# Four-stage attention sequence: agreement sum and first feed-forward products as high and low parts, constants in the plan, new orders

## The chip, the cores and the metric

The kernel runs on 1 core of one Trainium2 chip. The metric is device microseconds of that core, from one launch. Four compute engines work side by side: PE (TensorE), ACT (ScalarE), DVE (VectorE) and POOL (GpSimd); SP (SyncE) issues the DMAs. Each engine works through its own list of instructions in order, and they meet only through semaphores.

## The reference, cut to what matters

128 sequences of 64 tokens with 128 features pass through four layers, each of which attends to (or is gated by) the same context. All is float32.

```python
# layer 0: attention with a causal mask, 16 heads of 8, then
x = layer_norm(query + attn_out, ln1_g, ln1_b)
ffn = jax.nn.relu(x @ W1 + b1) @ W2 + b2          # W1: 128 x 512, W2: 512 x 128
out = layer_norm(x + ffn, ln2_g, ln2_b)
...
# layer 1: attention, 16 heads of 8, then
x = x + attn_out
h = jax.nn.gelu(x @ W1 + b1, approximate=True)
x = x + (h @ W2 + b2)
...
# layer 2: a gate between text and pooled vision
agreement = jnp.sum(text_proj * vision_proj, axis=-1, keepdims=True)
...
    routing_weights = jax.nn.softmax(coupling, axis=1)
    gate = jax.nn.sigmoid(gate_pre)
    fused = text_feat + gate * weighted_vision
    coupling = coupling + agreement
...
# layer 3: RMS norm, attention with 16 heads of 64, + hidden_states
```

## The kernel before, in words

The 128 sequences are cut into 16 groups `g` of 8 (512 tokens). One group goes through some 127 steps on PE. A step has a kind and an index, as `h.1.0`: kind `h`, layer 1, first quarter. The kinds that matter here, in the order in which a group needs them:

- `xT`, `cT`: transposes of the loaded tokens and context. `q`, `k`, `v`: projections; `S`, `shift`, `PT`, `O`: scores, the row maximum added by a product, transposed probabilities, and their product with V; `o`: output projection. All once for each of layers 0 and 1.
- `lnF.n`: transposes of the normalised rows back to features on partitions. ACT's `ln_out.n` then writes `x1T[0]` or `x2T`.
- `h.l.j`: product of quarter `j` of `W1_l` (128 by 128) with 512 tokens. ACT applies relu (`relu.j`) or gelu, and `f.l.j` adds the second product. In layer 0 `h` reads `x1T[0]`, which ACT's `ln_out.0` writes; in layer 1 it reads `x2T`, which DVE's `attout.1` writes.
- `ag`: the sum over the 128 partitions of `agree_in` (written by DVE's `agree`), as a product with a matrix of ones. `gp`: the gate's projection. From `ag` on DVE and ACT go `amax`, `route`, `gate_pre`, `gate`, `vis_route`, `fuse`, and PE's `lnT.2` transposes the result.
- `k3.p`, `v3.b`, `q3.p` (8 each) and `S3`, `shift3`, `PT3`, `O3`, `out3`: layer 3.

A float32 product is shown in the trace as two matmul instructions, a transpose as one. The projections `k`, `v`, `k3`, `v3` and `q3` are done in another way, by `split_mm` (L757): each operand is the sum of a high part in `float32r` and a low part (the operand minus its high part), and three `float32r` products are added: high by high, high by low, low by high. The high part of the context is written by ACT (`c_high`), the low part by DVE (`c_low`).

```python
def split_mm(o, lhsT, rhs, start=True):
    mm(o, lhsT[0], rhs[0], start=start, stop=False)
    mm(o, lhsT[0], rhs[1], start=False, stop=False)
    return mm(o, lhsT[1], rhs[0], start=False)
```

The order on each of PE, ACT, DVE and POOL is a table written out beforehand (`PLANS`): each step has a number, `TURN` times the group is added to it, and all steps of an engine are sorted by the sum (`program`). There is one table each for the first, second, next to last and last group, and one for the 12 between. Steps of neighbouring groups are so interleaved: while layer 3 of group 7 runs, layers 0 and 1 of group 8 do. A second table (`BANKS`) gives each step one of the 8 PSUM banks. A step waits for its inputs by semaphore counts, and for the release of its bank.

Ahead of the steps stand constants: DVE builds the masks, ACT and DVE and POOL split the weights (`w_high`, `w_low`), PE multiplies the text weights (`text_weights`), and SP issues all loads. In the loop SP loads `x` and the context of group `g + 1` (256 KB each) as soon as their buffers are free, and stores group `g - 2`.

## Time and profile before

| | us |
|---|---|
| median of 3 runs (lowest, highest) | 1432.81 (1432.17, 1433.66) |
| the profiled execution's own time | 1430.12 |
| its span in the profile | 1428.6 |
| PE busy | 1381.6 (97%) |
| DVE busy | 1066.1 (75%) |
| ACT busy | 957.4 (67%) |
| POOL busy | 549.0 (38%) |

The span is the time from the first to the last instruction that the profile shows. A matmul's duration in the profile is from its start to its modelled end, and matmuls overlap, so what one costs PE is read as the distance from its start to the start of the next.

### The profile page before, as it was taken

Reading aid. Unit: us, or ns where it says so; the run is one execution under the profiler, and the core shown is the slowest. Engines: PE = TensorE matmul, PEld = TensorE weight load, DVE = VectorE, ACT = ScalarE, POOL = GpSimd, SP = SyncE. Lnnn points to the kernel's source line nnn. Section 1 sums busy time; section 2 is a strip of 40 time slices with the busy share of each in tenths; the row PEclk is TensorE's granted clock in tenths of the full one; section 3 lists DMA queues with packets and bytes.
Section 4 is the critical chain, followed back from the end, with each engine's and each line's share of the span. In section 5 each row is a group of like instructions: output and inputs, shape, how many; then the busy total and the mean of one; then the engine's idle time right before and its main releaser. Section 6 shows DMA issues by size and latency. Waiting matters only on the chain.

```text
span 1428.6 us, 49510 instructions
## 1 busy us (share of the span) xinstructions
PE 1381.6 (97%) x20683; PEld 1058.8 (74%) x20683; DVE 1066.1 (75%) x2651; ACT 957.4 (67%) x1879; POOL 549.0 (38%) x571
## 2 busy tenths in 40 slices
PE   6799999999999999999999999999999999999988
PEld 4467778687787777778777787777778677786756
DVE  7588778686786867678686786867778687786753
ACT  4367666686776767667676776757667576676756
POOL 4143625234252433535234262433535244262412
PEclk9999999999999999999999999999999999999999
DMA  4000000000000000000000000000000000000000
GB/s 151 1 17 3 17 9 4 23 3 17 9 18 8 3 24 2 17 9 3 24 3 17 9 18 9 3 25 2 17 9 2 24 17 2 9 3 9 3 8 10
DMA packets 27802, 20.07 MB, mean 14 GB/s; under 512 B 1088, under 2 KB 27200, under 8 KB 27328
## 3 DMA queue, kind: packets, MB, share of 16 engines
q1 hardware_dynamic: 27584, 16.90, 4.0%
q8 instruction: 169, 2.77, 0.8%
q14 instruction: 49, 0.40, 0.1%
HBM read 12.70 MB, written 4.19 MB: 12 GB/s over the span
## 4 chain that ended last, share of the span: by engine, by line
PE 90%; DVE 5%; issue 2%; ACT 2%; POOL 1%; DMA 0%; SPq 0%; DVEq 0%; ACTq 0%; POOLq 0%
PE bank L755 75%; PE bank L764 15%; DVE negmax L1337 1%; DVE negmax L1489 1%; DVE sums L1495 1%; POOL prob L1195 0%; ACT probT L1074 0%; POOL rstd L1202 0%; DVE z L1406 0%; DVE stats L1391 0%; ACT prob L1142 0%; DMA vec<-in_vectors 0%; ACT prob L1067 0%; DVE sums L1342 0%; DVE half_ctx L1356 0%
## 5 line engine op out<-in xcount | busy, mean ns | idle before, releaser
L1195 POOL TENSOR_TENSOR prob<-prob,rinv 128x512 f32<-128x512 f32 x256 | 266.8, 1063 | 276.2 <-DVE rinv L1344 276.1
L1342 DVE TENSOR_REDUCE sums<-prob 128x8 f32<-128x512 f32 x256 | 169.7, 663 | 88.6 <-ACT prob L1067 88.0
L764 PE MATMUL bank<-cst,prob 128*128 128x128 f32 x1536 | 216.8, 276 | 2.3 <-POOL prob L1222 1.1
L1222 POOL TENSOR_TENSOR prob<-prob,rinv 128x512 f32<-128x512 f32 x128 | 131.8, 1042 | 213.9 <-DVE rinv L1499 213.8
L764 PEld LDWEIGHTS bank<-cst,prob 128*128 128x128 f32 x1536 | 173.3, 141 | 44.1 <-issue 24.8
L1074 ACT ACTIVATE probT<-bank 128x512 f32<-128x512 f32 x256 | 140.1, 610 | 81.9 <-PE bank L764 46.6
L1337 DVE TENSOR_REDUCE negmax<-bank 128x8 bf16<-128x512 f32 x256 | 158.9, 675 | 35.0 <-PE bank L755 34.9
L1067 ACT ACTIVATE prob<-bank 128x512 f32<-128x512 f32 x256 | 147.5, 602 | 43.1 <-PE bank L755 41.7
L1199 POOL TENSOR_TENSOR var_eps<-mv,ln_eps 128x4 f32<-128x4 f32 x48 | 15.9, 331 | 340.6 <-DVE mv L1396 340.6
L755 PE MATMUL bank<-negmax,ident_b 128*128 128x512 bf16 x384 | 132.6, 383 | 3.5 <-DVE negmax L1337 1.9
L755 PEld LDWEIGHTS bank<-wt,Q 128*128 128x128 f32 x1024 | 121.4, 192 | 9.5 <-issue 5.3
L755 PE MATMUL bank<-wt,Q 128*128 128x128 f32 x1024 | 125.9, 276 | 0.0
L1142 ACT ACTIVATE prob<-bank,rms_rows 128x256 f32<-128x256 f32 x256 | 103.5, 494 | 20.3 <-PE bank L755 16.9
L1150 ACT ACTIVATE prob3T<-bank 128x512 f32<-128x512 f32 x128 | 76.5, 619 | 52.4 <-PE bank L764 52.4
L1155 ACT ACTIVATE Q<-bank 128x512 f32<-128x512 f32 x128 | 70.5, 602 | 44.7 <-PE bank L755 44.7
L1489 DVE TENSOR_REDUCE negmax<-bank 128x8 bf16<-128x512 f32 x128 | 81.5, 669 | 21.9 <-PE bank L755 21.6
L1495 DVE TENSOR_REDUCE sums<-prob 128x8 f32<-128x512 f32 x128 | 85.2, 666 | 12.5 <-ACT prob L1142 12.3
L1134 ACT ACTIVATE Q<-bank 128x512 f32<-128x512 f32 x128 | 71.5, 598 | 18.9 <-PE bank L755 16.7
L1124 ACT ACTIVATE V<-bank 128x512 f32<-128x512 f32 x128 | 72.3, 601 | 16.7 <-PE bank L755 16.6
L755 PEld LDWEIGHTS bank<-K,Q 64*64 64x64 f32 x4096 | 66.4, 134 | 22.6 <-issue 17.8
L755 PEld LDWEIGHTS bank<-prob3T,V 64*64 64x64 f32 x4096 | 66.8, 134 | 20.7 <-issue 15.1
L755 PE MATMUL bank<-prob3T,V 64*64 64x64 f32 x4096 | 76.1, 221 | 5.5 <-issue 4.7
(170 smaller groups left out, 3041.3 us busy)
## 6 DMA issues: line engine op xcount, KB each, us to landing
x_in<-in_x SPq DMA_DIRECT2D x16, 256.0 KB, 3.0
c_in<-in_ctx SPq DMA_DIRECT2D x16, 256.0 KB, 3.7
out<-y SPq DMA_DIRECT2D x16, 256.0 KB, 2.6
Q<-in_split_weights SPq DMA_DIRECT2D x1, 1536.0 KB, 8.5
wt<-in_weights SPq DMA_DIRECT2D x1, 1024.0 KB, 10.3
wt<-in_weights SPq DMA_DIRECT2D x1, 640.0 KB, 5.4
wt<-in_weights SPq DMA_DIRECT2D x4, 128.0 KB, 10.4
cst<-in_constants SPq DMA_DIRECT2D x1, 229.0 KB, 2.7
```

The costliest lines, as they stand in the source:

```text
L755: return nc.tensor.matmul(o, lhsT, rhs, start=start, stop=stop, skip_group_check=True)
L764: last = nc.tensor.transpose(o[:, k * P:(k + 1) * P], src(k), ident)
L1067: nc.scalar.activation(prob[l][:, t].rearrange("p c k -> p (c k)"), bank(g, "S", l, u, t)[:, :], ACT.Exp, scale=SCALE8).then_inc(exp_ready ...
L1074: nc.scalar.activation(probT[:, t].rearrange("p s q -> p (s q)"), bank(g, "PT", l, u, t)[:, :], ACT.Identity).then_inc(probT_ready.sem, 1)
L1142: last = nc.scalar.activation(prob3[:, m % 2, :, i, :].rearrange("p (t e) k -> p t e k", e=2)[:, :, e, :], bank(g, "S3", m, e)[:, 256 * i: ...
L1150: nc.scalar.activation(prob3T[:, 4 * h:4 * h + 4, :].rearrange("p j q -> p (j q)"), bank(g, "PT3", m, h)[:, :], ACT.Identity).then_inc(pro ...
L1195: nc.gpsimd.tensor_tensor(pr, pr, ri, ALU.mult).then_inc(norm_ready.sem, 1)
L1222: nc.gpsimd.tensor_tensor(pr, pr, ri, ALU.mult).then_inc(norm3_ready.sem, 1)
L1337: nc.vector.tensor_reduce(negmax[l][:, t, :], bank(g, "S", l, u, t)[:, :].rearrange("p (c k) -> p c k", c=8), AX.X, ALU.max, negate=True). ...
L1342: nc.vector.tensor_reduce(sums[l][:, t, :], prob[l][:, t], AX.X, ALU.add).then_inc(sum_ready.sem, 1)
L1489: nc.vector.tensor_reduce(negmax3[:, m % 2, e, :], bank(g, "S3", m, e)[:, :].rearrange("p (c k) -> p c k", c=8), AX.X, ALU.max, negate=Tru ...
L1495: nc.vector.tensor_reduce(sums3[:, m % 2, 4 * h:4 * h + 4].rearrange("p j i -> p (j i)"), prob3[:, m % 2, 4 * h:4 * h + 4].rearrange("p j ...
```

## The change

- `ag` becomes two `float32r` products: ones by the high part of `agree_in`, and ones by its low part. ACT writes the high part (step `agh`), POOL the low part (`agl`).
- `h.l.j` becomes three `float32r` products by `split_mm`. ACT writes the high part of the tokens (`xh.l`), POOL the low part (`xl.l`). Both pairs of steps use one pair of buffers, `h_high` and `h_low`; `W1_0` and `W1_1` move from the plain weights to those that are split at the start.
- The constants become steps of the plan (`tx`, `wh`, `wl`, `mk`) and stand among the steps of group 0. The four parts of 1024 columns of `w_low` are now all made by POOL (before, two by POOL and one by DVE). The vector constants are loaded ahead of `x`.
- From group 2 on, SP loads `x` and the context in 4 pieces of 64 KB, each issued when the one before has landed.
- All orders and banks are new, and `TURN` is 84.402 where it was 85.718.

```diff
-for _n, _w in [("W1_0", 512), ("W2_0", 512), ("W1_1", 512), ("W2_1", 512), ("wo3", 1024)]:
+for _n, _w in [("W2_0", 512), ("W2_1", 512), ("wo3", 1024)]:
...
-SPLIT = {"Wk0": 0, "Wk1": 128, "wk3": 256, "wv3": 1280, "wq3": 2304}
-SPLIT_COLS = 3328
+SPLIT = {"Wk0": 0, "Wk1": 128, "wk3": 256, "wv3": 1280, "wq3": 2304, "W1_0": 3328, "W1_1": 3840}
+SPLIT_COLS = 4352
...
-TURN = 85.718
+TURN = 84.402
...
+        h_high = sb("h_high", [P, TOK], F32R)
+        h_low = sb("h_low", [P, TOK], F32R)
...
+        PARTS = [slice(SPLIT[name], SPLIT[name] + 2 * TOK) for name in ("wk3", "wv3", "wq3", "W1_0")]
...
+        def landed(group):
+
+            return 16 * (min(group + 1, WHOLE) + CH * max(group + 1 - WHOLE, 0))
...
+            def load(tile, source, loaded, g):
+                if g < WHOLE:
+                    rows = source[bass.ds(g * TOK, TOK), :].rearrange("(c p) f -> p c f", p=P)
+                    sp.dma_start(tile[:, :, :], rows).then_inc(loaded, 16)
+                    return
+                for k in range(CH):
+                    if k:
+                        sp.wait_ge(loaded, landed(g - 1) + 16 * k)
+                    sp.dma_start(tile[:, k, :], source[bass.ds(g * TOK + k * P, P), :]).then_inc(loaded, 16)
...
-            load(0)
             sp.dma_start(vec[:, :], vectors).then_inc(constants_loaded, 16)
+            load(x_in, x, x_loaded, 0)
+            load(c_in, ctx_in, c_loaded, 0)
...
                                  wo3_rows[64 * e:64 * e + 64, :, a, :]).then_inc(rest_loaded, 16)
-            sp.wait_ge(low_v, 1)
-            sp.dma_start(gamma[:, :], gamma_rows).then_inc(rest_loaded, 16)
-            sp.dma_start(beta[:, :], beta_rows).then_inc(rest_loaded, 16)
 
             for g in range(G):
                 if g + 1 < G:
+                    sp.wait_ge(*cT_filled(g))
+                    load(c_in, ctx_in, c_loaded, g + 1)
                     sp.wait_ge(*xT_filled(g))
-                    sp.wait_ge(*cT_filled(g))
                     sp.wait_ge(*xb_ready(g))
-                    load(g + 1)
+                    load(x_in, x, x_loaded, g + 1)
+                if g == 0:
+                    sp.wait_ge(*low_square_ready(0, 1))
+                    sp.dma_start(gamma[:, :], gamma_rows).then_inc(rest_loaded, 16)
+                    sp.dma_start(beta[:, :], beta_rows).then_inc(rest_loaded, 16)
                 if g >= 2:
...
                 elif kind == "h":
                     l, j = index
                     if g == 0:
-                        pe.wait_ge(rest_loaded, REST)
-                    pe.wait_ge(*(ln_out(g, 0) if l == 0 else attout_ready(g, 1)))
-                    mm(bank(g, "h", l, j)[:, :], w(f"W1_{l}", j * P), (x1T[0] if l == 0 else x2T)[:, :])\
+                        pe.wait_ge(*low_part_ready(0, 3))
+                    pe.wait_ge(*h_low_ready(g, l))
+                    split_mm(bank(g, "h", l, j)[:, :], w_split(f"W1_{l}", j * P), (h_high[:, :], h_low[:, :]))\
                         .then_inc(h_filled.sem, 1)
                 elif kind == "f":
                     l, j = index
+                    if g == 0:
+                        pe.wait_ge(rest_loaded, REST)
                     if j == 0:
...
                 elif kind == "ag":
-                    pe.wait_ge(*agree_in_ready(g))
-                    mm(bank(g, "ag")[:, :], ones[:, :], agree_in).then_inc(ag_filled.sem, 1)
+                    pe.wait_ge(*agree_low_ready(g))
+                    mm(bank(g, "ag")[:, :], ones[:, :], h_high[:, :], stop=False)
+                    mm(bank(g, "ag")[:, :], ones[:, :], h_low[:, :], start=False).then_inc(ag_filled.sem, 1)
...
-            def text_weights():
...
+            for kind, index, g in PROGRAM["PE"]:
                 step(kind, index, g)
...
+                elif kind == "wh":
...
+                    else:
                         act.wait_ge(split_rest_loaded, 16)
+                        cols = PARTS[i - 2]
+                        nc.scalar.activation(w_high[:, cols], staged(cols), ACT.Identity).then_inc(high_part_ready.sem, 1)
...
+                elif kind == "agh":
+                    act.wait_ge(*agree_in_ready(g))
+                    act.wait_ge(*last_h(g, 1))
+                    if g == 0:
+                        nc.scalar.activation(ones[:, :], half[:, 0:1].broadcast_to([P, P]), ACT.Identity, scale=-2.0)
+                    nc.scalar.activation(h_high[:, :], agree_in, ACT.Identity).then_inc(agree_high_ready.sem, 1)
+                elif kind == "xh":
+
+                    l, = index
+                    if l == 0:
+                        act.wait_ge(*ln_out(g, 0))
+                        if g:
+                            act.wait_ge(*ag_filled(g - 1))
+                    else:
+                        act.wait_ge(*attout_ready(g, 1))
+                        act.wait_ge(*last_h(g, 0))
+                    nc.scalar.activation(h_high[:, :], (x1T[0], x2T)[l][:, :], ACT.Identity).then_inc(h_high_ready.sem, 1)
...
+                elif kind == "wl":
+                    i, = index
+                    pool.wait_ge(*high_part_ready(0, i + 2))
+                    nc.gpsimd.tensor_tensor(w_low[:, PARTS[i]], staged(PARTS[i]), w_high[:, PARTS[i]], ALU.subtract)\
+                        .then_inc(low_part_ready.sem, 1)
...
+                elif kind == "agl":
+                    pool.wait_ge(*agree_high_ready(g))
+                    nc.gpsimd.tensor_tensor(h_low[:, :], agree_in, h_high[:, :], ALU.subtract)\
+                        .then_inc(agree_low_ready.sem, 1)
+                elif kind == "xl":
+                    l, = index
+                    pool.wait_ge(*h_high_ready(g, l))
+                    nc.gpsimd.tensor_tensor(h_low[:, :], (x1T[0], x2T)[l][:, :], h_high[:, :], ALU.subtract)\
+                        .then_inc(h_low_ready.sem, 1)
```

What stands where on the engines, at the three places that the prediction speaks of. On PE between the output projection `o.1` of group 8 and its first `h.1` product, before (`aT,wt` is `o.1`, `cst,prob` are transposes of group 9, `causal_rows` and `room 128x2x64` are `S.0.1` of group 9, `x2T,wt` the four `h.1`):

```order
L755 MATMUL bank<-aT,wt 128x512
L764 MATMUL bank<-cst,prob 128x128 x4
L755 MATMUL bank<-causal_rows,causal_pick 128x8x32 x8
L755 MATMUL bank<-room 128x2x64 x16
L755 MATMUL bank<-x2T,wt 128x512 x4
L755 MATMUL bank<-room,wt 128x512
L755 MATMUL bank<-negmax,ident_b 128x512
```

and now (`wv_high`, `wv_low` are `v.1` of group 9):

```order
L783 MATMUL bank<-aT,wt 128x512
L792 MATMUL bank<-cst,prob 128x128 x12
L783 MATMUL bank<-wv_high,c_high 128x256
L783 MATMUL bank<-wv_low,c_high 128x256
L783 MATMUL bank<-wv_high,c_low 128x256
L783 MATMUL bank<-wv_high,c_high 128x256
L783 MATMUL bank<-wv_low,c_high 128x256
L783 MATMUL bank<-wv_high,c_low 128x256
L783 MATMUL bank<-causal_rows,causal_pick 128x8x32 x8
L783 MATMUL bank<-room 128x2x64 x16
L783 MATMUL bank<-h_high,w_high 128x512
L783 MATMUL bank<-h_low,w_high 128x512
```

Three groups of transposes and `v.1` stand ahead of `S.0.1` where one group of transposes did, and each `h.1` is three rows.

On PE between the last `f.1` product of group 8 (`room,wt`) and its `ag` (`room,ones`), before:

```order
L755 MATMUL bank<-room,wt 128x512
L755 MATMUL bank<-pooled,wt 128x8
L764 MATMUL bank<-cst,prob 128x128 x4
L755 MATMUL bank<-probT,Vm 32x128 x32
L764 MATMUL bank<-cst,prob 128x128 x4
L755 MATMUL bank<-vis,wt 128x8 x2
L755 MATMUL bank<-room,ones 128x512
L764 MATMUL bank<-cst,prob 128x128 x4
```

and now (`h_high,ones` and `h_low,ones` are `ag`):

```order
L783 MATMUL bank<-room,wt 128x512 x2
L792 MATMUL bank<-cst,prob 128x128 x4
L783 MATMUL bank<-probT,Vm 32x128 x32
L792 MATMUL bank<-cst,prob 128x128 x8
L792 MATMUL bank<-cst,x_in 128x128 x4
L792 MATMUL bank<-cst,prob 128x128 x4
L783 MATMUL bank<-w_high,c_high 128x512
L783 MATMUL bank<-w_low,c_high 128x512
L783 MATMUL bank<-w_high,c_low 128x512
L783 MATMUL bank<-h_high,ones 128x512
L783 MATMUL bank<-h_low,ones 128x512
```

Four groups of transposes, `xT` and one `v3` stand beside `O.0.0` where two groups of transposes and two small products did.

On POOL at the start, before:

```order
L1185 ISA
L1185 TENSOR_TENSOR xb<-x_in,bo_rows 128x512
L1175 TENSOR_TENSOR w_low<-Q,w_high 128x1024 x2
L1195 TENSOR_TENSOR prob<-prob,rinv 128x512 x8
L1199 TENSOR_TENSOR var_eps<-mv,ln_eps 128x4
L1202 TENSOR_TENSOR rstd<-var_eps,half 128x4
```

and now:

```order
L1237 ISA
L1237 TENSOR_TENSOR w_low<-Q,w_high 128x1024 x3
L1244 TENSOR_TENSOR prob<-prob,rinv 128x512 x8
L1237 TENSOR_TENSOR w_low<-Q,w_high 128x1024
L1232 TENSOR_TENSOR xb<-x_in,bo_rows 128x512
L1248 TENSOR_TENSOR var_eps<-mv,ln_eps 128x4
L1251 TENSOR_TENSOR rstd<-var_eps,half 128x4
L1260 TENSOR_TENSOR h_low<-x1T,h_high 128x512
```

Three parts of `w_low` stand ahead of the eight `prob` of group 0, a fourth behind them, and `xb` has moved from the first place to behind that.

## Rows read from the trace of the kernel before

**Rows 1.** The page, busy time and share of the span.
```profile
PE 1381.6 (97%) x20683; PEld 1058.8 (74%) x20683; DVE 1066.1 (75%) x2651; ACT 957.4 (67%) x1879; POOL 549.0 (38%) x571
```
**Rows 2.** Waits of PE: us in total, times, longest us.
```profile
PE bank L755 <- issue: 7.5, 20, 1.2
```
**Rows 3.** Stretches: start:end, us, busy by engine (instructions), granted clock, DMA share, GB/s.
```profile
784.00:869.60 85.60, 85.30 (x1295) 65.83 (x1295) 65.76 (x164) 59.73 (x118) 34.14 (x36) 1.00 0.04 11
...
1376.50:1428.60 52.10, 41.33 (x693) 32.93 (x693) 23.68 (x55) 29.27 (x65) 10.63 (x12) 0.99 0.03 7
```
**Rows 4.** Timeline of PE: start us, us, engine, line, op, count; transposes and float32 products.
```profile
779.98 0.60 PE L764 MATMUL bank<-cst,prob 128*128 128x128 f32 x4
780.41 1.02 PE L755 MATMUL bank<-room,wt 128*128 128x512 f32 x2
781.27 0.28 PE L755 MATMUL bank<-pooled,wt 128*128 128x8 f32 x2
...
782.04 1.16 PE L755 MATMUL bank<-probT,Vm 64*32 64x128 f32 x64
783.13 0.66 PE L764 MATMUL bank<-cst,prob 128*128 128x128 f32 x4
...
784.02 1.10 PE L755 MATMUL bank<-room,ones 128*128 128x512 f32 x2
784.95 0.27 PE L764 MATMUL bank<-cst,prob 128*128 128x128 f32 x1
```
**Rows 5.** Timeline of PE: `float32r` products, behind float32 ones and behind others.
```profile
702.59 0.48 PE L755 MATMUL bank<-c_high,w_high 128*128 128x512 f32 x1
702.91 0.39 PE L755 MATMUL bank<-c_low,w_high 128*128 128x512 f32 x1
...
721.31 0.40 PE L755 MATMUL bank<-yn_high,w_high 128*128 128x512 f32 x1
...
722.01 0.40 PE L755 MATMUL bank<-yn_high,w_high 128*128 128x512 f32 x1
```
**Rows 6.** Instructions of one tile: duration ns min/median/max, first and last start us.
```profile
L1044 ACT ACTIVATE c_high<-bank x16: 589/597/618, 10.6 to 1233.1; 128x512 fp32r<-128x512 f32 x16
...
L1175 POOL TENSOR_TENSOR w_low<-Q,w_high x2: 2354/2359/2364, 20.2 to 22.6; 128x1024 fp32r<-128x1024 f32 x2
...
L1195 POOL TENSOR_TENSOR prob<-prob,rinv x256: 1039/1043/1514, 25.8 to 1358.4; 128x512 f32<-128x512 f32 x128
...
L1383 DVE SCALAR_TENSOR_TENSOR x1T<-bank,vec,x2T x16: 699/701/751, 95.9 to 1374.9; 128x512 f32<-128x512 f32 x16
```
**Rows 7.** Timeline of PE behind `o.1` of group 8, to its first `h.1`.
```profile
768.33 0.60 PE L764 MATMUL bank<-cst,prob 128*128 128x128 f32 x4
768.87 0.40 PE L755 MATMUL bank<-causal_rows,causal_pick 32*128 32x256 bf16 x8
...
770.09 3.70 PE L755 MATMUL bank<-x2T,wt 128*128 128x512 f32 x8
```
**Rows 8.** Timeline of ACT and POOL at the start.
```profile
12.20 1.06 ACT L1048 ACTIVATE w_high<-Q 128x1024 fp32r<-128x1024 f32 x1 [0.97 <-DMA Q<-in_split_weights]
...
25.84 4.04 POOL L1195 TENSOR_TENSOR prob<-prob,rinv 128x512 f32<-128x512 f32 x4 [0.93 <-DVE rinv L1344]
```
**Rows 9.** Timeline of PE at the start: `lnF.0` and `h.0` of group 0.
```profile
45.47 1.08 PE L764 MATMUL bank<-cst,z 128*128 128x128 f32 x4 [2.95 <-DVE z L1406]
47.51 5.12 PE L755 MATMUL bank<-x1T,wt 128*128 128x512 f32 x6 [0.96 <-ACT x1T L1081]
```
**Rows 10.** The stretch around it, columns as in rows 3.
```profile
40.00:50.00 10.00, 6.08 (x24) 3.79 (x23) 3.72 (x15) 1.26 (x2) 3.75 (x4) 0.77 0.00 0
```
**Rows 11.** Timeline of PE in the last group: `o.1`, `ag` and `lnT.2`.
```profile
1365.11 1.10 PE L755 MATMUL bank<-aT,wt 128*128 128x512 f32 x2 [0.39 <-DVE aT L1363]
...
1376.53 1.10 PE L755 MATMUL bank<-room,ones 128*128 128x512 f32 x2 [0.96 <-DVE room L1414]
...
1384.78 0.63 PE L764 MATMUL bank<-cst,x2T 128*128 128x128 f32 x4 [1.46 <-DVE x2T L1449]
```

More of the change, by code:

```diff
@@ L24 @@
 NBANK = 8
+WHOLE = 2
 DUOS = GB // 2
@@ L1028, in _ @@
         def _(act):
-            act.wait_ge(split_first_loaded, 16)
-            first = slice(0, FIRST_SPLIT)
-            nc.scalar.activation(w_high[:, first], first_stage, ACT.Identity).then_inc(high_first, 1)
-            act.wait_ge(squares_loaded, 16)
-            for l in range(2):
-                last = nc.scalar.activation(wv_high[:, l, :], w(f"Wv{l}"), ACT.Identity)
-            last.then_inc(high_v, 1)
-            act.wait_ge(constants_done, 2)
             def step(kind, index, g):
@@ L1059, in step @@
                     last.then_inc(qm_ready.sem, 1)
-                    if g == 0 and l == 0:
-                        for name, high in (("wv3", high_v3), ("wq3", high_q3)):
-                            cols = slice(SPLIT[name], SPLIT[name] + 2 * TOK)
-                            nc.scalar.activation(w_high[:, cols], staged(cols), ACT.Identity).then_inc(high, 1)
                 elif kind == "exp":
@@ L1129, in step @@
                     if g == 0:
-                        for low in (low_k3, low_v3, low_q3):
-                            act.wait_ge(low, 1)
+                        act.wait_ge(*low_part_ready.whole(0))
                     if g:
@@ L1156, in step, with last_h @@
                                          ACT.Identity).then_inc(ctx3_ready.sem, 1)
+            def last_h(g, l):
+                return max((h_filled(g, l, j) for j in range(FT)), key=lambda filled: filled[1])
             quads = [(*index, g) for kind, index, g in PROGRAM["PE"] if kind == "O"]
@@ L1317, in step @@
                         dve.wait_ge(*ffn_step(g - 1, 0, FT - 1))
+                    if g and l == 1:
+                        dve.wait_ge(*fused_ready(g - 1))
                     for k in range(2):
```

775 lines of the change are left out of this document (397 added, 378 removed).

## The prediction

> **What bounds the kernel now.** I read the page first. PE is busy for 97% of the span, the others for 75, 67 and 38% [rows 1]. Then the waits of PE: the largest entry, 7.5 us in 20 pieces, is "issue", time in which the profile shows nothing that PE waited for [rows 2]. Then the stretches: from one `ag` to the next in the middle of the run, 85.60 us, PE is busy for 85.30, DVE for 65.76, ACT for 59.73, POOL for 34.14; behind the last `ag`, in 52.10 us, PE is busy for only 41.33 [rows 3]. So there are three regimes. In the middle some 14 groups run at PE's pace, and every us taken from PE is a us of the run, as long as no new wait opens. At the start and in the last group there is no other group's work to put beside, and the time is a chain from engine to engine; there PE's saving is worth little, and a longer chain costs in full.
>
> What a product costs PE is the distance between starts. A float32 product of 512 columns takes 781.27 - 780.41 = 0.86 us, and `ag` 784.95 - 784.02 = 0.93 [rows 4]. Three `float32r` products take 722.01 - 721.31 = 0.70, 0.233 each; the first behind float32 work costs more, 0.32 (702.91 - 702.59), an entry of 0.09 [rows 5].
>
> **Part 1, `h` as three products.** Each of the 128 products saves 0.86 - 0.70 = 0.16 us of PE. Four of them (group 0, layer 0) and four (group 15, layer 1) lie in the chains of start and end and are counted there; 120 x 0.16 = 19.2 us.
>
> **Part 2, `ag` as two.** 0.93 - 2 x 0.233 = 0.46 us; 15 of them, without the last group's: 6.9 us.
>
> **Part 3, the new order's entries.** In the tables, `float32r` work between the first and the last `ag` is begun behind other work 159 times before and 209 times now, since single `k3`, `v3` and `h` stand between other steps. 50 x 0.09 = 4.5 us lost. This could be less (an entry behind a `shift` may be hidden in part) or nothing; I take it whole and keep 0 as its other end.
>
> **Part 4, the new waits in the middle.** Each pair of parts adds one ACT pass and one POOL subtraction between a result and its product. ACT's `c_high`, the same pass, is 0.60 us; POOL's subtraction of 1024 columns is 2.36, so 1.18 for 512 [rows 6]. With two handoffs of some 0.07 that is 1.9 us. Is it covered? Before `h.1`: `o.1` has left PE at 768.33. The path to `h.1` was DVE's `attout.1` alone (some 0.75; `ffn.1`, an operation of the same kind, is 0.70 [rows 6]), and PE filled the time until 770.09 with one group of transposes and `S.0.1`, which takes 770.09 - 768.87 = 1.22 [rows 7]. Now PE has three groups of transposes (780.41 - 779.98 = 0.43 each [rows 4]), `v.1` (six products of 256 columns, as many columns as a `k3`: 0.70 and an entry) and `S.0.1`: 3.3 us. The path is a start of 0.2, 0.75, 0.60, 1.18 and handoffs: 2.9. It fits, by 0.4. On ACT `xh.1` stands behind one `probT`, on POOL `xl.1` behind the norm of an earlier tile (1.04 [rows 6]); both should be through by then. Before `ag`: 0.70 for `ffn.1` [rows 6], as much for `agree`, 0.60, 1.18 and four handoffs are 3.6 us; PE has four groups of transposes, `O.0.0` (783.13 - 782.04 = 1.09 [rows 4]), `xT` and a `v3`: 4.0. Between `lnF.0` and `h.0` PE has four `k3` or `v3`, two groups of transposes and `gv`, about 4 us, against 2.6. So I cost the middle's waits at nothing. The margins are thin: if the cover of one place is 0.4 us short, that is 0.4 x 15 = 6 us. The engines themselves have room: ACT gets 3 x 0.60 = 1.8 us more per group on 59.7, POOL 3.5 on 34.1 [rows 3], of a group of some 84.
>
> The Trainium skill has a rule against this placing (SBUF — State Buffer, "Who interferes with whom"): a DVE instruction with two SBUF inputs contends with a GpSimd instruction that reads SBUF, and whichever comes second blocks until the other is done. POOL's norm, 1.043 us in the median, does reach 1.514 at times [rows 6]. By it each of the three subtractions of a group could be late by 0.47 us, of which the margins above swallow 0.4; the sum would be 1 to 3 us less gain. I leave it in the range.
>
> **Part 5, the start.** Before, DVE builds masks and text rows ahead of `c_low`, and POOL begins its norms at 25.84 us [rows 8], behind two parts of `w_low` of 2.36 each [rows 6]. Now `k.0` and `S.0.0` no longer wait for `text_weights`. But POOL makes three parts ahead of its first norm, 7.1 us. They need the staged weights: ACT's first split started at 12.20, when they had landed [rows 8], and they have grown from 1.5 to 2.0 MB, so some 14; one pass of ACT of 1.0 and three parts end at 22 us. The norms begin near 22 rather than 25.84: 3.8 us earlier, and they, not DVE, set the first transposes. Behind them stand a fourth part (2.4) and `xb`, both done before `attout.0` needs `xb`. Then 1.9 us of `xh.0` and `xl.0` come in ahead of `h.0`, which so starts 1.9 us earlier than the 47.51 of before. There PE had stood idle for 2.95 and 0.96 us [rows 9], and in that stretch its granted clock was 0.77 of full speed [rows 10], as it fell from 2.4 to 1.2 GHz behind the idle time. Now `k3.1` and `cT` stand in the second gap; if the clock stays up, the stretch behind is 2 us shorter or more. Together I take 4 us gained; ends 0 and 7.
>
> **Part 6, the last group.** From `o.1` to `ag` it was 1376.53 - 1365.11 = 11.4 us, from there to `lnT.2` 8.25 [rows 11]. Two of the 1.9 us detours are added, part of the first hidden beside `out3.3`; four products save 0.16 each and `ag` 0.46: 3.8 - 0.6 - 0.5 - 0.7 = 2 us lost. PE then has only 4 us of `k3` and `v3` between `ag` and `lnT.2` where it had 6, so it idles there for 3.5 us instead of 1.46 [rows 11]. An idle time of 2.95 is what the clock fell behind at the start [rows 9, 10]; if it falls here, the eight `q3`, 5.6 us, may take up to twice as long. Ends 0 and +7; I take 2.
>
> **Code and loads.** The smaller loads leave gaps for the fetches of code, and PE's 7.5 us of "issue" [rows 2] may shrink; 128 more matmuls bring a fetch or two more. Nothing, with ends of 3 us either way. Constants in the plan cost nothing beyond part 5.
>
> **Sum.** 19.2 + 6.9 - 4.5 + 4 - 2 = 23.6 us less. From the profiled execution's 1430.1 (span 1428.6) that is 1406.5; that execution was 2.7 us below the median of the runs, so against 1432.8 I predict 1409.2, 1.6% faster.
>
> The Trainium skill (FP8 and Floating Point Precision, "TensorE Precision Notes") says that true FP32 takes 4 passes through the array. By that a product would save a quarter of 0.86, 0.215 us, not 0.16, and the 120 would give 25.8 us; the time would be 1402.6.
>
> **The rivals.**
> - *Half of it is eaten.* Each of the three detours is uncovered by some 0.2 us (a norm of POOL in front, a DVE and POOL conflict), 15 x 0.6 = 9 us, or the clock falls in the last group, up to 7. Gain 8 to 16 us: 1417 to 1425. For it: margins of 0.4 us, and the idle time of part 6. Against: PE is idle for only 0.3 us of 85.6 today [rows 3], though its order has equally short paths. Chance 0.14.
> - *Products cheaper than in rows 5.* The three products of an `h` share their operands and overlap better than those of `q3`, by 0.05 us each time (6 us), or entries cost nothing (4.5): gain 28 to 34, 1399 to 1405. Against it: the products of rows 5 share theirs as well, and take 0.70 wherever they stand together. The four passes of the Trainium skill's precision page are this case. Chance 0.06.
> - *Slower: the detours stay on PE's path.* POOL works in order, and the subtraction stands behind norms of other tiles; if it starts only when a late norm is through (1.04 to 1.51 [rows 6]), `h.0`, `h.1` and `ag` each wait. Fully uncovered, 3 x 1.9 x 15 = 86 us against 24: 1495. It decides against the change from 24 / 45 = 0.52 us of new wait at each of the three places, 0.9 us more than I count at the two tight ones. For it: three new handoffs across three engines in each group. Against: POOL is busy for 40% of a group [rows 3], and the cover counted in part 4 is longer than each path. Chance 0.03.
> - *It does not do what it says*: the saving of PE is all used up by new waits and the new order, as in the first rival but over 20 us. Within 3 us of 1432.8. Chance 0.02.
>
> **The numbers.** My forecast has 0.75. The range takes the ends of start, end and entries and part of the first rival: 1402 to 1418, with some 0.2 outside. A measurement of this kernel can tell about 0.2% (3 us) from no change. Slower by more than that: the third rival, 0.03; within it, the fourth, 0.02; faster 0.95.
>
> **What would show it.** In the changed profile: `ag` to `ag` in the middle near 84.5 us, with PE's idle time as small as before; the four `h.1` 2.9 us from first to next step instead of 3.5; two `ag` products 0.23 us apart; POOL's first norm near 22 us; `ag` to the end some 53 us. Waits of PE for `h_low` above a few us in all would show part 4 wrong; a clock below 1.00 in the last 50 us, part 6.

## The result, and the profile after

The changed kernel takes 1420.69 us (median of 4 runs, 1419.94 to 1423.92), beside 1433.19 for the kernel before on the same chip: a ratio of 0.9918, 95% interval 0.9901 to 0.9935, so 0.9% or 12.5 us faster. I had predicted 1409.2, with 1402 to 1418. The sign is right and half of the gain is missing. The profiled execution took 1420.15 us, with a span of 1418.4.

The page of the changed kernel, busy time and share of the span, beside [rows 1]:

```profile
PE 1359.7 (96%) x20811; PEld 1081.0 (76%) x20811; DVE 1066.1 (75%) x2650; ACT 988.5 (70%) x1929; POOL 600.8 (42%) x620
```

PE's busy time fell by 21.9 us and the span by 10.2. So PE did get cheaper, and it now stands idle for 58.7 us where it was 47.0. PE's waits in the changed kernel (us in total, times, longest us):

```profile
PE bank L783 <- issue: 11.0, 25, 1.6
...
PE bank L783 <- ACT probT L1108: 4.7, 14, 1.3
...
PE bank L783 <- POOL h_low L1260: 2.5, 2, 1.8
PE bank L783 <- POOL h_low L1255: 2.2, 12, 0.3
```

L1260 is `xl`: two waits, one in the first group and one in the last, so both `h` are covered in the middle. L1255 is `agl`: twelve small waits, one in each of groups 2 to 12 and one in the last. "issue" grew from 7.5 to 11.0 [rows 2]. The stretch from one `ag` to the next in the middle and the one behind the last `ag`, beside [rows 3]:

```profile
773.10:858.45 85.35, 84.23 (x1301) 67.35 (x1301) 66.22 (x164) 61.37 (x121) 36.95 (x38) 1.00 0.04 11
1365.10:1418.40 53.30, 41.26 (x688) 32.89 (x688) 23.50 (x55) 29.87 (x66) 10.64 (x12) 0.97 0.03 8
```

PE idles for 1.12 us of group 8 where it did for 0.3. The mean time of a group, over groups 3 to 12, fell from 86.0 to 85.1 (the shortest ones from 85.5 to 84.5). By landmarks of PE the profiled executions differ so:

| stretch | before | after | difference | predicted, about |
|---|---|---|---|---|
| start to `ag` of group 3 | 353.7 | 346.9 | -6.8 | -8 |
| to `ag` of group 12 | 775.0 | 767.0 | -8.0 | -13 |
| to `o.1` of group 15 | 236.4 | 237.0 | +0.6 | -4 |
| to the end | 63.5 | 67.5 | +4.0 | +2 |

The predicted column takes some 3, 9 and 2.9 periods of 8 x 0.16 + 0.46 - 0.30 = 1.44 us each, with 4 us gained at the start and 2 lost in the last group. All four rows fall short, the middle and the last three groups most.

### The profile page after: what moved, and what is told of

Its sections match the earlier page's. It is cut to its first block, busy times and chain, and to the rows that moved or that the text cites. A ratio compares the mean times of both kernels' runs of the same rounds, so it can differ in the third digit from the quotient of the medians.

```text
span 1418.4 us, 50014 instructions
## 1 busy us (share of the span) xinstructions
PE 1359.7 (96%) x20811; PEld 1081.0 (76%) x20811; DVE 1066.1 (75%) x2650; ACT 988.5 (70%) x1929; POOL 600.8 (42%) x620
## 3 DMA queue, kind: packets, MB, share of 16 engines
q8 instruction: 170, 2.79, 0.9%
## 4 chain that ended last, share of the span: by engine, by line
PE 80%; DVE 8%; ACT 4%; issue 4%; POOL 3%; DMA 1%; SPq 0%; ACTq 0%; DVEq 0%
PE bank L783 68%; PE bank L792 12%; ACT probT L1108 1%; DVE negmax L1556 1%; DVE sums L1562 1%; DVE negmax L1404 1%; DVE room L1384 1%; POOL h_low L1255 1%; ACT prob L1192 1%; DMA Q<-in_split_weights 1%; POOL prob L1244 1%; ACT h_high L1122 1%; POOL w_low L1237 0%; ACT Q L1205 0%; DVE sums L1409 0%
## 5 line engine op out<-in xcount | busy, mean ns | idle before, releaser
L1244 POOL TENSOR_TENSOR prob<-prob,rinv 128x512 f32<-128x512 f32 x256 | 261.8, 1045 | 177.2 <-DVE rinv L1411 175.3
L1280 POOL TENSOR_TENSOR prob<-prob,rinv 128x512 f32<-128x512 f32 x128 | 131.8, 1045 | 246.2 <-DVE rinv L1566 246.2
L792 PE MATMUL bank<-cst,prob 128*128 128x128 f32 x1536 | 211.8, 275 | 5.4 <-POOL prob L1244 2.7
L1101 ACT ACTIVATE prob<-bank 128x512 f32<-128x512 f32 x256 | 143.3, 598 | 44.1 <-PE bank L783 40.5
L1175 ACT ACTIVATE V<-bank 128x512 f32<-128x512 f32 x128 | 75.5, 599 | 70.9 <-PE bank L783 69.6
L1205 ACT ACTIVATE Q<-bank 128x512 f32<-128x512 f32 x128 | 72.8, 606 | 52.5 <-PE bank L783 52.2
L1423 DVE TENSOR_SCALAR half_ctx<-bank,cst,vec 128x126 f32<-128x126 f32 (+1 forms) x128 | 46.4, 403 | 78.3 <-PE bank L783 78.3
L1248 POOL TENSOR_TENSOR var_eps<-mv,ln_eps 128x4 f32<-128x4 f32 x48 | 9.7, 201 | 212.2 <-DVE mv L1463 211.5
L1170 ACT ACTIVATE K<-bank 128x512 f32<-128x512 f32 x128 | 74.1, 598 | 24.1 <-PE bank L783 22.9
L783 PEld LDWEIGHTS bank<-K,Q 64*64 64x64 f32 x4096 | 66.4, 134 | 26.2 <-issue 23.8
L783 PEld LDWEIGHTS bank<-prob3T,V 64*64 64x64 f32 x4096 | 66.9, 134 | 24.3 <-issue 21.1
```

The source lines that it names most:

```text
L783: return nc.tensor.matmul(o, lhsT, rhs, start=start, stop=stop, skip_group_check=True)
L792: last = nc.tensor.transpose(o[:, k * P:(k + 1) * P], src(k), ident)
L1101: nc.scalar.activation(prob[l][:, t].rearrange("p c k -> p (c k)"), bank(g, "S", l, u, t)[:, :], ACT.Exp, scale=SCALE8).then_inc(exp_ready ...
L1175: nc.scalar.activation(V3[:, b // 2, b % 2].rearrange("p j d -> p (j d)"), bank(g, "v3", b)[:, :], ACT.Identity).then_inc(v3_ready.sem, 1)
L1244: nc.gpsimd.tensor_tensor(pr, pr, ri, ALU.mult).then_inc(norm_ready.sem, 1)
L1280: nc.gpsimd.tensor_tensor(pr, pr, ri, ALU.mult).then_inc(norm3_ready.sem, 1)
```

## Experiments

Each ratio is against the kernel before, timed on the same chip; one thousandth is 1.4 us. Kernels timed on different chips are compared by their ratios.

**Each half of the change undone.** First the split of `ag` (`agh` and `agl` are left out):

```
-                    pe.wait_ge(*agree_low_ready(g))
-                    mm(bank(g, "ag")[:, :], ones[:, :], h_high[:, :], stop=False)
-                    mm(bank(g, "ag")[:, :], ones[:, :], h_low[:, :], start=False)
+                    pe.wait_ge(*agree_in_ready(g))
+                    mm(bank(g, "ag")[:, :], ones[:, :], agree_in)
```

> The changed kernel (1420.7) with `ag` as one float32 product again; its order and all else are kept. My prediction's term (15 x 0.46 = 6.9) gives 1427.6. By the changed trace, where the step `ag` takes 0.63 us instead of 0.94, 4.7 us: 1425.4. Rival, the detour over ACT and POOL ahead of `ag` and the entry eat the gain: 1420 to 1422.

Measured 1421.24, ratio 0.9918 (0.9902 to 0.9933), the same as the changed kernel's: **the split of `ag` is worth nothing** that these times can tell (the two intervals leave some 3 us), and the rival holds. The traces say it more sharply: `v3` and `ag` with the waits behind them take 6.79 us of a middle group in both. Then the split of `h` (`xh` and `xl` are left out, W1 stays plain):

```
-                    pe.wait_ge(*h_low_ready(g, l))
-                    split_mm(bank(g, "h", l, j), w_split(f"W1_{l}", j * P), (h_high, h_low))
+                    pe.wait_ge(*(ln_out(g, 0) if l == 0 else attout_ready(g, 1)))
+                    mm(bank(g, "h", l, j), w(f"W1_{l}", j * P), (x1T[0] if l == 0 else x2T))
```

> The changed kernel with `h` as float32 products of x1T and x2T again (W1 plain, no split of it at the start), order kept. By the prediction's price of 0.16 each, 128 x 0.16 = 20.5, and the start's and end's detours given back (some 3): 1438. If the detours of the middle cost 0.3 us each and more, 32 x 0.3 = 10 less: 1428 to 1430.

Measured 1436.51, ratio 1.0025 (1.0011 to 1.0039): the split is worth 0.0107, 15.3 us give or take 3, all its detours paid; close to the first of the two expectations. And both undone:

> The changed kernel without both splits: what is left against the kernel before are the new orders, the loads in pieces and the start. If orders cost nothing beyond their entries (4.5) and the start gives 4: 1433, as the kernel before. If the new orders themselves lose (steps that wait more, code gaps in dense bursts), 1438 to 1445. If the detours ate the gain, it is 1433 or less, since nothing but the edits is missing.

Measured 1436.59, ratio 1.0033 (1.0022 to 1.0044). What is left of the change, orders, pieces and start, costs 4.7 us (3.2 to 6.3). The trace, of the slowest of its executions (1441.2), shows two places. In the middle it is 0.26 us a group. These are not entries: PE begins `float32r` work 11 times in a middle group both in this run and in the kernel before, and spends 21.0 and 21.1 us on it. What is new between the `ag` of groups 3 and 12 is a wait of PE that the kernel before does not have there:

```profile
PE bank L777 <- ACT probT L1101: 1.9, 9, 0.3
```

That is 0.21 us a group. From `o.1` of group 15 to the end it is 69.2 us where it was 63.5; 1.5 of that is a lower clock under the eight `q3` (7.1 us instead of 5.6), and the runs with one of the two splits have 66.0 and 66.4.

In PE's own rows the `ag` of group 8 reads so, in the changed kernel and then with one float32 product:

```profile
772.52 0.39 PE L783 MATMUL bank<-w_high,c_low 128*128 128x512 f32 x1
773.09 0.47 PE L783 MATMUL bank<-h_high,ones 128*128 128x512 f32 x1 [0.17 <-POOL h_low L1255]
773.40 0.40 PE L783 MATMUL bank<-h_low,ones 128*128 128x512 f32 x1
773.72 1.16 PE L783 MATMUL bank<-probT,Vm 64*32 64x128 f32 x64
```

```profile
772.99 0.40 PE L780 MATMUL bank<-w_high,c_low 128*128 128x512 f32 x1
773.23 1.02 PE L780 MATMUL bank<-room,ones 128*128 128x512 f32 x2
774.18 1.16 PE L780 MATMUL bank<-probT,Vm 64*32 64x128 f32 x64
```

From the last `v3` product to `O.0.1` it is 1.20 us against 1.19. Products that follow each other start 0.23 apart; here 0.57 passes before the first `ag`, so PE waits 0.33 (the row's bracket shows only what exceeds the running product, 0.17). The pair then takes 0.63, not 0.47, where the float32 product takes 0.95: the first starts 0.31 before the second, and `O.0.1` follows 0.32 behind that.

**What POOL's subtraction costs.** The second product of each pair reads the high part again, and `xl` and `agl` are left out:

> The changed kernel in which the second product of each pair reads the high part again, so that nothing waits for POOL's subtraction, which is left out (output without the low parts, the count of matmuls is the same). If the waits of POOL's detours ate the missing 11 us: 1409 to 1412. If they were covered in the middle, as I predicted, only start and end gain, 1.2 us for each of some 4 places: 1415 to 1418. If products or orders are the cause, also 1415 to 1418; below 1414 speaks for the waits.

Measured 1414.39, ratio 0.9872 (0.9855 to 0.9889), 6.6 us less than the changed kernel. It lies between the two expectations. By the trace a middle group is 0.36 us shorter, at `ag` (`v3` with the wait behind it 5.79 instead of 6.16, `ag` 0.56 instead of 0.63), and the last group's path from `o.1` to `ag` 1.4; `h.0` and `h.1` in the middle are unchanged to 0.01. 14 x 0.36 + 1.4 is 6.4.

**Where the wait of `ag` comes from.** `agh` and `ag` later, in groups 2 to 13:

```
-   ACT: agh@94.125        PE: v3.0@96.336 ag@99.037 gp@99.995
+   ACT: agh@96.050        PE: v3.0@96.336 ag@99.994 gp@99.995
```

> The changed kernel, in groups 2 to 13 with `agh` moved behind the `probT` that follow it on ScalarE and `ag` moved behind `O.0.1` and `q.0` on PE; nothing else. Theory: `ag` gave nothing because PE waits 0.32 us for `h_low` in each of some 11 groups. Then the wait goes and 3 to 4 us come back: 1417. If the later `ag` only shifts the wait to `lnT.2`, or the 0.32 us were not a wait but the cost of the products: 1420 to 1422.

Measured 1418.3, ratio 0.9904 (0.989 to 0.9917), no clear difference from 0.9918. The waits for L1255 are down from twelve to one, but PE's wait has not gone, it has changed its name. `O.0.1` now comes right behind the last `v3` product and waits for its `probT`:

```profile
772.52 0.39 PE L783 MATMUL bank<-w_high,c_low 128*128 128x512 f32 x1
773.10 1.15 PE L783 MATMUL bank<-probT,Vm 64*32 64x128 f32 x64 [0.18 <-ACT probT L1108]
```

The distance is 0.58, as long as before, `v3` with the wait takes 6.17 us of a middle group (6.16 in the changed kernel), and PE's waits for `probT` between the `ag` of groups 3 and 12 grow from 9 to 19. A middle group takes 84.82 instead of 85.13 all the same, by 0.15 in `q.0`, which `ag` now follows (0.81 to the next start instead of 0.96), and by 0.15 in `O3` (4.88 instead of 5.03), the bursts below. So the theory of this run failed, though its time came out near. The chain in the changed kernel, group 8 (DVE, ACT and POOL rows):

```profile
768.83 0.75 DVE L1450 SCALAR_TENSOR_TENSOR x1T<-bank,vec,x2T 128x512 f32<-128x512 f32 x1 [0.17 <-PE bank L783]
769.62 1.14 DVE L1481 TENSOR_TENSOR room<-x1T,gv 128x512 f32<-128x512 f32 x1
...
770.46 0.60 ACT L1108 ACTIVATE probT<-bank 128x512 f32<-128x512 f32 x1 [2.26 <-PE bank L783]
770.95 0.63 ACT L1122 ACTIVATE h_high<-room 128x512 fp32r<-128x512 f32 x1
...
766.16 4.05 POOL L1244 TENSOR_TENSOR prob<-prob,rinv 128x512 f32<-128x512 f32 x4 [7.31 <-DVE rinv L1411]
771.65 1.29 POOL L1255 TENSOR_TENSOR h_low<-room,h_high 128x512 fp32r<-128x512 f32 x1 [1.44 <-ACT h_high L1122]
```

From the end of `f.1.3` (768.63) to `ag` (773.09) it is 4.46 us; I had 3.6. `agree` takes 1.14, not 0.70: in eleven groups it starts 0.45 us behind the start of POOL's fourth norm and ends 0.55 behind that norm's end, while it takes 0.68 to 0.69 in the two groups without a norm beside it. `sums` (a reduction of one SBUF tensor) started within a norm takes as long as with POOL idle (medians 0.674 and 0.677, 195 and 87 of them). This is the rule of the Trainium skill (SBUF — State Buffer, "Who interferes with whom") in both halves: two SBUF inputs contend, a reduction does not. Is it the cause of the wait? `agree` as a copy with one SBUF operand:

```
-   nc.vector.tensor_tensor(seqs(agree_in), seqs(x1T[1][:, :]), over_tokens(gv[:, cg, 1, :]), ALU.mult)
+   nc.vector.tensor_copy(agree_in, x1T[1][:, :])
```

> The changed kernel, with DVE's `agree` as a copy of x1T (the factor gv is left out, so the output is another): one SBUF operand instead of two, all else is kept. In the changed kernel `agree` takes 1.14 us in groups 2 to 13, in which it starts 0.45 us behind a norm of POOL, and 0.68 to 0.69 in the two in which no POOL instruction runs. Theory, the two contend because DVE reads two SBUF operands: 0.69 beside the same norm, PE's wait for `h_low` ahead of `ag` goes from 0.3 to under 0.1 us in each group, 1417 to 1419. If any DVE work beside a norm is late: 1.1 us, 1420 to 1422.

Measured 1418.59, ratio 0.9911 (0.9894 to 0.9927), and **my theory failed twice**. The copy, 0.42 us alone, takes 0.88 beside the norm, so one SBUF operand is not enough to be free of it; the same section says that a copy in a 2-port mode contends as well, and the row agrees. And although `agree` ended 0.27 earlier, the wait stayed: `v3` with the wait 6.17, as before. `agh` is held by the `probT` ahead of it on ACT, which waits for PE's transposes. Two more runs settle it, first with `agh` ahead of that `probT`:

```
-   ACT: agh@94.125
+   ACT: agh@93.000
```

> The changed kernel, in groups 2 to 13 with `agh` ahead of the `probT` of the next group's first tile on ScalarE, not behind it. In the changed kernel `agree` ends at 770.76, that `probT` holds ScalarE from 770.46, `agh` starts at 770.95 and PE waits 0.33 for `ag`. With `agh` first it can start at 770.83 or so: the wait falls only to 0.2, since DVE's late `agree` now holds it, 1419 to 1421.

> As a_first, and with `agree` as a copy of x1T (without the factor gv) as in a_one, where it took 0.88 us beside the norm and PE's wait stayed at 0.33. Theory: `agree` behind POOL's norm and `agh` behind `probT` each hide the other; with both gone `agh` starts 0.3 us earlier than in a_first and PE's wait for `ag` falls below 0.1 us: `v3` in the middle goes from 6.16 to 5.9 us for a group, 1417 to 1419. If it stays above 0.25, the cause is in the subtraction or the handoffs.

a_first: 1418.59, ratio 0.9908 (0.9889 to 0.9926). a_first_one: 1412.84, ratio 0.9864 (0.9849 to 0.9878). Their PE rows at `ag` of group 8, in this order:

```profile
771.73 0.39 PE L783 MATMUL bank<-w_high,c_low 128*128 128x512 f32 x1
772.12 0.47 PE L783 MATMUL bank<-h_high,ones 128*128 128x512 f32 x1
```

```profile
769.93 0.39 PE L783 MATMUL bank<-w_high,c_low 128*128 128x512 f32 x1
770.16 0.39 PE L783 MATMUL bank<-h_high,ones 128*128 128x512 f32 x1
```

The distance is 0.57 in the changed kernel, 0.39 here and 0.23 with both obstacles gone. So each link hides the other: by these rows, taking away DVE's delay alone changes nothing (0.57), taking away ACT's place alone gives half. `v3` and `ag` of a group together fall from 6.79 to 6.37, which is 0.42 of the middle's 0.62 us; the rest is in `O3` (5.03 to 4.80), the bursts below.

**The old orders with the new products.** `h` as three products, but each engine in the order of before; `xh` right behind `ln_out.0` and ahead of `gelu`, `xl` ahead of POOL's next step (EXTRA holds these steps, `ag` is plain):

```
-TURN = 84.402
+TURN = 85.718
...
+    placed += EXTRA[engine]
     return [step[1:] for step in sorted(placed, key=lambda step: step[0])]
```

> The order, the banks and the timetable of the kernel before on all engines, with `h` as three products; `xh` is put behind `ln_out.0` and ahead of `gelu`, `xl` ahead of POOL's next step; `ag` is plain; the start is in the before's order. From the trace of before, `h.1` would stand 1.2 to 1.5 us later than its cover (`PT.0.0.3` and `S.0.1`), `h.0` 0.4 to 0.6: some 1.7 us lost against 1.28 gained in each of 15 groups, so 1436 to 1442. If the new orders buy nothing, it is 1433 - 19 = 1414 or a few us above it.

Measured 1490.68, ratio 1.0397 (1.0368 to 1.0427), far above what I expected. PE's waits there:

```profile
PE bank L786 <- POOL h_low L1263: 61.8, 32, 4.7
```

32 waits, 1.9 us on average. Group 8 at `h.0`, ACT and POOL:

```profile
741.21 0.63 ACT L1135 ACTIVATE h_high<-x1T 128x512 fp32r<-128x512 f32 x1
...
742.56 1.01 POOL L1254 TENSOR_TENSOR rstd<-var_eps,half 128x4 f32<-128x4 f32 x1
743.53 1.26 POOL L1263 TENSOR_TENSOR h_low<-x1T,h_high 128x512 fp32r<-128x512 f32 x1
```

`h_high` is ready at 741.84, and POOL, in order, takes another group's `rstd.2` first, which itself had to wait for DVE. I had counted a free POOL. In each of groups 3 to 12 `xl.0` so starts 1.7 us behind `h_high`. That is my placement: in the changed kernel `xl.0` stands ahead of `rstd.2`. At `h.1` POOL starts at once (0.08 behind `h_high`), and the 1.4 to 1.5 us that PE waits there are the bare detour without cover. Of the 61.8 us 38.6 are at `h.0`, some 16 of them (an estimate, 10 x 1.6) by this placement, and 23.1 at `h.1`. So the slower rival of the prediction is real as a mechanism. What keeps it out of the changed kernel is the new order, worth some 70 us with these products (an old order with `xl.0` better placed was not run), and costing 4.7 without them.

**Loads.** WHOLE = 16 instead of 2:

> The changed kernel with each load of x and context whole again (WHOLE = 16), not in pieces of 64 KB. If the pieces leave room for the fetches of code: PE's waits without a cause grow from 11.0 us to 14 or more, and the time to 1423 or more. If they do nothing, 1420 to 1422 and about 11 us of such waits. If the pieces themselves disturb, below 1419.

Measured 1420.47, ratio 0.991 (0.9896 to 0.9924), with 10.1 us of "issue": the pieces do nothing that can be seen.

**Code.** In some bursts of short products PE stops though it waits for no semaphore. The last `O3` of group 14, in the changed kernel:

```profile
1347.91 0.73 PE L783 MATMUL bank<-prob3T,V 64*64 64x64 f32 x33
1350.27 0.69 PE L783 MATMUL bank<-prob3T,V 64*64 64x64 f32 x31 [1.63 <-issue]
```

Counting distances over 0.5 us between neighbours of one burst, there are 11 such stops with 11.1 us, against 5 with 5.8 before; four of the 11, with 5.3 us, stand between the `ag` of group 12 and `o.1` of group 15; between the `ag` of groups 12 and 15 PE's "issue" waits are 4.6 us against 1.6. The next run shifts all of PE's code:

```
-            pe.wait_ge(constants_loaded, 16 * 2)
+            for _ in range(128):
+                pe.wait_ge(constants_loaded, 16 * 2)
```

> The changed kernel with 127 more satisfied waits at the very start of PE's program, hidden ahead of the first load, so that every later instruction lies further on in the code. In the changed kernel PE stalls 11 times (11.1 us in all) in the middle of an O3, S3 or O burst of 32 or 64 short products, in the kernel before 5 times (5.8 us). Theory, these are fetches of code whose boundary falls into a burst: the stalls move to other bursts, and their sum changes by up to 5 us either way, the time with it: 1416 to 1425, not at the same places. If they belong to those steps themselves, they stay where they are, 1420 to 1422.

Measured 1417.09, ratio 0.9904 (0.9886 to 0.9922), no clear difference from 0.9918; the 128 waits were not quite hidden (`k.0` of group 0 starts at 15.3, not 11.9). But the stops moved, to 6 with 6.6 us at other places, and that `O3` is whole:

```profile
1349.99 1.16 PE L784 MATMUL bank<-probT,Vm 64*32 64x128 f32 x64
1351.07 1.16 PE L784 MATMUL bank<-prob3T,V 64*64 64x64 f32 x64
```

So they belong to the place in the code, not to the step. In the stretch from `ag` of group 12 to `o.1` of group 15 no stop is left, and it takes 233.2 us instead of 237.0. The start of the same execution lost 5.0 us (`ag` of group 0 at 100.8, not 95.8), so its time does not show it.

That they are fetches of code the traces show. Code comes in packets of 16 KB on a DMA queue of its own (q8, 170 packets, 2.79 MB in the changed kernel). Between 1345 and 1351, around the stop above, the changed kernel moves a single packet, one of this queue, from 1347.53 to 1348.77 (stretches, columns as in rows 3):

```profile
1346.20:1347.50 1.30, 1.24 (x52) 1.10 (x55) 0.00 (x0) 0.91 (x2) 0.00 (x0) 1.00 0.00 0
1347.50:1348.80 1.30, 1.14 (x65) 0.80 (x48) 0.73 (x3) 0.03 (x1) 0.00 (x0) 1.00 0.06 13
1348.80:1350.10 1.30, 0.00 (x0) 0.00 (x0) 0.51 (x2) 0.00 (x0) 0.00 (x0) 1.00 0.00 0
```

PE goes on at 1350.27, 1.50 us behind the packet's end. It is so each time: of the 110 stops in the fifteen traces every one ends 1.19 to 1.59 us behind the end of such a packet, where only 4 to 7% of the products of these bursts start that long behind one. So the stops are waits for code. Which instructions a packet holds, and why it comes too late at these places and in time at others, stays open. Their number varies where PE's code is the same (9 with 8.6 us in a_whole, 4 with 4.5 in a_first_one), so some 3 of the 5 us is all I'd put down to the change, as an estimate.

**The last group.** `h.1` and `ag` of group 15 plain, with W1_1 loaded into the free `c_in`:

```
+                    if (g, l) == (G - 1, 1):
+                        mm(bank(g, "h", l, j)[:, :], c_in[:, j, :], x2T[:, :])
...
+                    if g == G - 1:
+                        mm(bank(g, "ag")[:, :], x_in[:, 0, :], agree_in)
```

> The changed kernel, with `h.1` and `ag` of the last group as plain float32 products again (W1_1 loaded once more into the free c_in, ones into the free x_in, no split steps there). Theory: the two detours on the last chain cost 2.8 us between `o.1` and `ag`, and up to 1.5 us of slower `q3` behind them: 1416 to 1418. If the last chain was as long for another reason (the order of the tables), it stays within 1 us of the changed kernel, 1420 to 1422.

Measured 1420.35, ratio 0.9914 (0.9901 to 0.9927), hardly anything; from `o.1` to `ag` it is 13.5 us instead of 14.2. PE in its last group:

```profile
1353.43 2.05 PE L789 MATMUL bank<-wt,Q 128*128 128x128 f32 x16 [0.17 <-ACT Q L1221]
1355.32 2.74 PE L789 MATMUL bank<-x2T,c_in 128*128 128x512 f32 x6
...
1363.82 0.79 PE L789 MATMUL bank<-w_high,c_high 128*128 128x512 f32 x1
...
1365.61 1.02 PE L789 MATMUL bank<-room,x_in 128*128 128x512 f32 x2
```

`agree` ends at 1363.87, but the order has `v3.3` and `k3.2` ahead of `ag`, which comes at 1365.61; and `out3.3` stands ahead of `h.1`, whose x2T is ready at 1354.06. In the changed kernel these fillers lie in the shadow of the detours; with the detours gone they are the path. The last run moves them and takes a_late along:

```
-   out3.3@168.977 (group 14)   ag@110.359 (group 15)
+   out3.3@190.372              ag@106.000
```

> A version meant to beat both: `agh` and `ag` late as in the run a_late (1418.3), the last group's `h.1` and `ag` plain as in a_last, and in the last group's order `out3.3` of group 14 behind `f.1.3` and `ag` right behind it, ahead of `k3.3`, `gp`, `v3.3` and `k3.2`. Theory: a_last gained only 0.4 us because its own order held `ag` back, 1.7 us behind `agree`, and `h.1` 1.3 us behind `attout.1`; both go, so 1418.3 - 0.4 - 3 = 1415. If the chain of the last group isn't what sets the end, 1418.

Measured **1413.14**, ratio 0.9873 (0.9859 to 0.9888): 1.3% faster than the kernel before, and its interval lies below the changed kernel's. The same place:

```profile
1348.55 1.13 PE L789 MATMUL bank<-aT,wt 128*128 128x512 f32 x2
1350.61 2.81 PE L789 MATMUL bank<-x2T,c_in 128*128 128x512 f32 x6 [0.94 <-DVE x2T L1460]
...
1359.38 1.10 PE L789 MATMUL bank<-room,x_in 128*128 128x512 f32 x2
```

From `o.1` to `ag` it is 10.8 us, after 14.2 in the changed kernel and 11.4 before [rows 11], and to the end 62.1 instead of 67.5.

## Why the prediction was half right

**Part 1, `h`: right.** A middle group is 1.31 us longer without the split (86.44 against 85.13), 0.164 for each of its eight products; I had 0.16. Start to start the eight take 5.85 us as three products each and 7.06 as float32 ones, 0.15 each with the entries in it. Undone in all, with its detours at start and end, it is worth 15.3 us. The Trainium skill's four passes (FP8 and Floating Point Precision, "TensorE Precision Notes"), read as four times a float32r product, would give 0.215; the measurement decides for 0.15 to 0.164. In the changed kernel's rows one `h` is

```profile
759.88 0.40 PE L783 MATMUL bank<-h_high,w_high 128*128 128x512 f32 x1
760.12 0.39 PE L783 MATMUL bank<-h_low,w_high 128*128 128x512 f32 x1
760.35 0.40 PE L783 MATMUL bank<-h_high,w_low 128*128 128x512 f32 x1
760.58 0.39 PE L783 MATMUL bank<-h_high,w_high 128*128 128x512 f32 x1
```

**Part 2, `ag`: wrong.** The term was 6.9 us and the run without the split shows 0. Two errors meet: the pair costs 0.63 and not 0.47, as 2 x 0.233 left out the way into and out of a pair that stands alone, which leaves 0.32 us a group (0.95 less 0.63); and the wait of part 4, 0.33, takes just that.

**Part 3, entries: right; the rest of the order: wrong, the largest miss.** A middle group has 14 entries instead of 11, and the eight `h` take 5.85 us where 24 x 0.233 is 5.6: 0.25 us a group, where I had 0.30. But most of these entries come with the split of `h` (209 in all, 168 without it, 159 before), and without both splits the new order still costs. I had no term for that: apart from the entries I took an order as free once the new waits were covered. What it costs in the middle is 0.26 us a group, with a new wait for `probT` of 0.21 in it; more is in the last group. Which displaced step makes `probT` late was not tried.

**Part 4, the waits: right for `h`, wrong for `ag`.** `h.0` and `h.1` are covered in the middle, as counted. Before `ag` I had 3.6 us of path (its terms add up to 3.5) against 4.0 of cover; measured were 4.46 and 4.13 (768.63 to 772.76). The step that failed is this sum: it has no term for a `probT` ahead of `agh` on ACT nor for a norm beside `agree` (that what stands ahead "should be through by then" I had weighed for `h.1` alone, where it held). I timed each link alone, `agree` at 0.70 and POOL's subtraction at 1.18, half of a 1024-column one. It takes 1.29, `agree` 1.14, and ACT was held by a `probT`. The contention stood in the prediction with 0.47 us, close to the 0.45 by which `agree` is late, but that is luck: it was meant for POOL's three subtractions, which it left alone (1.26 to 1.30 us in all of them), and it stood as a reserve of the range, not at DVE's `agree`, which falls beside a norm in every middle group.

**Part 5, the start: right in its mechanism, smaller in size.** POOL's first norm came at 21.5 and the granted clock of 40 to 50 us is 1.00 after 0.77 [rows 8, 10]. But at the `ag` of group 0 only 2.4 us are left of it (95.8 after 98.2), not 4, and the other runs with this start, a_phase apart, have it at 95.5 to 99.3. In the runs that split `h`, the first norm begins 8.1 to 8.7 us behind ACT's first pass over the staged weights, and that starts between 13.1 and 15.6, where I had 14:

```profile
21.54 4.07 POOL L1244 TENSOR_TENSOR prob<-prob,rinv 128x512 f32<-128x512 f32 x4
...
40.00:50.00 10.00, 7.41 (x48) 6.50 (x49) 3.43 (x8) 4.92 (x8) 5.05 (x4) 1.00 0.11 33
```

**Part 6, the last group: direction right, half the size.** It lost 4.0 us in this trace, not 2. The detours are there (`h.1` 4.1 us behind `o.1`, after 2.7), and the clock did fall, as feared but later and not ahead of `lnT.2`: it was 0.90 from 1373 to 1390, and the first `q3` products stand 0.43 apart, nearly twice the 0.23 to which they then return, as at 1.2 and at 2.4 GHz:

```profile
1381.02 0.77 PE L783 MATMUL bank<-yn_high,w_high 128*128 128x512 f32 x1 [1.68 <-DVE yn_low L1538]
...
1382.01 0.63 PE L783 MATMUL bank<-yn_high,w_low 128*128 128x512 f32 x1
1382.44 0.63 PE L783 MATMUL bank<-yn_high,w_high 128*128 128x512 f32 x1
...
1384.62 0.39 PE L783 MATMUL bank<-yn_high,w_high 128*128 128x512 f32 x1
1384.85 0.39 PE L783 MATMUL bank<-yn_low,w_high 128*128 128x512 f32 x1
```

That is 1.5 us for the eight `q3` (7.1 instead of 5.6). It is no fixed part of the change: a_ag, a_h, a_whole and a_phase, with the same order, ran them in 5.7, and the idle time of 1.68 ahead of them stood in the kernel before too (1.69), where they took 5.6. In a_whole and a_phase, with both splits, the last group is 66.1 and 65.9 us, 2.5 over the kernel before, so where the clock holds there 2 was near. But I had read it by its products and detours and not by its new order: without detours it still takes 64.8 (a_last), and 62.1 with its order moved as well (d_best), where the kernel before has 63.5.

**The code: inside its ends.** I took 0 with 3 us either way; more stops in bursts cost about 3.

Together, by the times of the runs: the split of `h` gives 15.3 us, that of `ag` nothing, and what is left of the change loses 4.7. Sorted in the same way, my terms were some 14 for `h` (20.5 for 128 products, less its 41 entries and its detours at start and end), 5.5 for `ag` (6.9 and what the last group adds), and 5 for what is left (the start without its detour, less nine entries). So the step that failed most is what the new order costs, by nearly 10 us, and after it `ag`, by 5 to 7; `h` did 1 or 2 better. These are good to some 3 us each, and the three measured ones add up to 10.6, not 12.5. The stops and the last group lie within these parts, not beside them. In size it is the first rival, "half of it is eaten", whose gain of 8 to 16 us held. Its mechanism was true of one detour in three, and it had the order's own cost no more than the forecast.

## What to carry to other kernels

Undo each half of a change on its own before believing the sum: here one half gave 15 us and the other nothing. And run the change with both halves undone: what was thought to be only their frame, the new order, cost 4.7 us here. When a product is made cheaper by way of two more engines, the order has to be built around the detour first: the same products cost 58 us in the old order, some of it by one step of POOL placed badly, and gain in the new one. When a wait is moved away, compare the distance between the rows around it and not only the name of the wait: in a_late the name went and the 0.3 us stayed. On a chain without other work to hide it, keep the plain product, and then look at the order again, as fillers that were free in a wait's shadow become the path when the wait goes.
